# Attention and routing of eight batches: the small matrix products spread over all sixteen units of a batch, q's two halves on either side of the seam

## The diff under test

The pieces are put in other units. For batches after the first the list was x_t in unit 0, q in 1 and 2, the projection of the batch before in 3 and 4, k in 5 and 6, v in 7 and 8, bounds in 9, the four transpositions of h2 in 10, route in 11, nothing in 12 to 15. It becomes q's second half in 0, k in 1 and 2, the projection in 3 and 4, bounds in 5, one tile of v in each of 6 to 9, half of h2's transpositions in 10 and in 11, route in 12, and for the batch after the next half of x_t in 13 and in 14 and q's first half in 15. VectorE's list follows that order: q is read right after the last group's transposition and before its combination, the split of k and the first layer norm come earlier, `residual1` is cut in two. ScalarE's small exponential of the router moves into unit 13, GpSimd's `rstd` of the first norm ahead of `values`.

```diff
--- before.py
+++ after.py
@@ -477,8 +477,8 @@
                         act.wait_ge(s["st_done"], 2 * g + half + 1)
                         nc.scalar.activation(probs[u % 4][:, 2 * half:2 * half + 2, :],
                                              s_ps[:, 2 * half:2 * half + 2, :], ACT.Exp).then_inc(s["exp_done"], 1)
-                if not first(b):
-                    router_exp(b.plus(-1))
+                    if u == 13 and not first(b):
+                        router_exp(b.plus(-1))
 
             def router_exp(b):
                 act.wait_ge(s["lgs_ready"], b.n + 1)
@@ -677,11 +677,11 @@
                 if not first(b):
                     rstd(ve2, rs2, mv2, pv.n, "aggr2", "ve2_done", "rstd2")
                     modulate2(pv)
+                if loads_ahead(b):
+                    rstd(ve1, rs1, mv1, b.plus(2).n, "aggr1", "ve1_done", "rstd1")
                 if not last(b):
                     values(nx)
                     residual(nx)
-                if loads_ahead(b):
-                    rstd(ve1, rs1, mv1, b.plus(2).n, "aggr1", "ve1_done", "rstd1")
 
             batches(pool, body)
             bl = Batch(0, B - 1)
@@ -909,7 +909,7 @@
                     dve.wait_ge(s["y_done"], 2 * b.n)
                 nc.vector.transpose(attn_t[:, :], attn[:, :, :].rearrange("p a c -> p (a c)")).then_inc(s["attn_t_ready"], 1)
 
-            def residual1(b):
+            def gate_y(b):
                 dve.wait_ge(s["y_done"], 2 * b.n + 2)
                 dve.wait_ge(s["xg_ready"], b.n + 1)
                 nc.vector.tensor_tensor(yg[:, :, :], m_ps[:, 1, :].rearrange("p (t d) -> p t d", d=D),
@@ -920,6 +920,8 @@
                     dve.wait_ge(x1_out[b.par], 16 * b.k)
                 nc.vector.tensor_tensor(x1[b.par][:, :, :], yg[:, :, :], xg[b.par][:, :, :], ALU.add
                                         ).then_inc(s["x1_ready"], 1)
+
+            def stats_x1(b):
                 dve.wait_ge(s["x1_ready"], b.n + 1)
                 statistics(x1[b.par], st2, mv2, b.n, "stats2", "aggr2")
 
@@ -1021,46 +1023,55 @@
             def body(b):
                 nx, pv = b.plus(1), b.plus(-1)
                 hn, hp = not last(b), not first(b)
+                ahead_of = b.plus(2)
+                if first(b):
+                    modulate1(nx)
                 if hp:
                     pv_out(pv, 3)
                 if hn:
-                    modulate1(nx)
+                    q_out(nx)
                 if hp:
                     combine(pv, 3)
                     attn_t_out(pv)
                 if hn:
-                    q_out(nx)
                     q_square(nx)
-                pv_out(b, 0)
-                if hp:
-                    residual1(pv)
-                combine(b, 0)
+                if first(b):
+                    pv_out(b, 0)
+                    combine(b, 0)
                 if hn:
                     k_out(nx)
                     k_square(nx)
+                    split_k(nx)
                 if hp:
+                    gate_y(pv)
+                    pv_out(b, 0)
+                    stats_x1(pv)
+                    combine(b, 0)
                     ln2_apply(pv)
-                if hn:
-                    split_k(nx)
+                    if hn:
+                        bound(nx)
+                if loads_ahead(b):
+                    ln1(ahead_of)
                 pv_out(b, 1)
+                combine(b, 1)
                 if hn:
                     v_out(nx)
+                if first(b):
                     bound(nx)
+                if hn:
+                    row_maxima(nx)
+                if loads_ahead(b):
+                    ln1_apply(ahead_of)
                 if hp:
                     h2_t_out(pv, 0)
-                combine(b, 1)
-                if hn:
-                    row_maxima(nx)
+                pv_out(b, 2)
                 if hp:
                     logits(pv)
-                pv_out(b, 2)
+                combine(b, 2)
                 if loads_ahead(b):
-                    ln1(b.plus(2))
-                combine(b, 2)
+                    modulate1(ahead_of)
                 if hp:
                     router(pv)
-                if loads_ahead(b):
-                    ln1_apply(b.plus(2))
                 if last(b):
                     pv_out(b, 3)
 
@@ -1348,14 +1359,18 @@
         def _(pe):
             mm = nc.tensor.matmul
 
-            def transposes(bank, src, done):
-                for t in range(T):
+            def transposes(bank, src, done, part=None):
+                for t in range(T) if part is None else range(T)[half_tiles(part)]:
                     ins = nc.tensor.transpose(m_ps[:, bank, t * P:(t + 1) * P], src(t), ident)
-                ins.then_inc(s[done], 1)
-
-            def x_t(b):
-                pe.wait_ge(s["xhat_ready"], 4 * (b.n + 1))
-                transposes(0, lambda t: xhat[:, t, :], "xt_done")
+                if part != 0:
+                    ins.then_inc(s[done], 1)
+
+            def x_t(b, part=None):
+                if part != 1:
+                    pe.wait_ge(s["xhat_ready"], 4 * (b.n + 1))
+                    if b.at_least(3):
+                        pe.wait_ge(s["lg_turned"], b.n - 2)
+                transposes(0, lambda t: xhat[:, t, :], "xt_done", part)
 
 
             def halves(part):
@@ -1375,13 +1390,13 @@
                     at = slice(i * L // 2, (i + 1) * L // 2)
                     mm(m_ps[:, bank, at], wk_by[:, :], h_t[:, at], start=True, stop=True).then_inc(s["k_done"], 1)
 
-            def v_proj(b, part=None, bank=1):
-                if b.at_least(2) and part != 1:
+            def v_proj(b, tiles=range(T), bank=1):
+                if b.at_least(2) and tiles[0] == 0:
                     pe.wait_ge(s["y_used"], b.n - 1)
-                for i in halves(part):
-                    for t in (2 * i, 2 * i + 1):
-                        ins = mm(m_ps[:, bank, t * D:(t + 1) * D], h_t[:, t * P:(t + 1) * P], wv_sb[:, :], start=True, stop=True)
-                    ins.then_inc(s["v_done"], 1)
+                for t in tiles:
+                    ins = mm(m_ps[:, bank, t * D:(t + 1) * D], h_t[:, t * P:(t + 1) * P], wv_sb[:, :], start=True, stop=True)
+                    if t % 2:
+                        ins.then_inc(s["v_done"], 1)
 
             def bounds(b, bank=0):
                 pe.wait_ge(s["sq_ready"], 2 * (b.n + 1))
@@ -1407,9 +1422,6 @@
 
                     pe.wait_ge(s["v_ready"], b.n + 1)
                     hold(pe)
-                    if b.at_least(2):
-                        pe.wait_ge(s["h2t_ready"], b.n - 1)
-                        hold(pe)
                     for h in range(H):
 
                         rows_of, pair_of = slice(h // PAIRS * ROWS, (h // PAIRS + 1) * ROWS), h % PAIRS
@@ -1465,9 +1477,10 @@
                     ins = mm(y, attn_t[:, t * P:(t + 1) * P], wo_sb[:, :], start=True, stop=True)
                 ins.then_inc(s["y_done"], 1)
 
-            def h2_tr(b):
-                pe.wait_ge(s["h2_ready"], b.n + 1)
-                transposes(0, lambda t: h2e[b.par][:, t, 0:D], "h2t_done")
+            def h2_tr(b, part):
+                if part == 0:
+                    pe.wait_ge(s["h2_ready"], b.n + 1)
+                transposes(0, lambda t: h2e[b.par][:, t, 0:D], "h2t_done", part)
 
             def route(b):
 
@@ -1507,7 +1520,8 @@
             def body(b):
                 nx, pv = b.plus(1), b.plus(-1)
                 hn, hp = not last(b), not first(b)
-                x_at, q_at, k_at, v_at, bound_at, row_at = (3, 4, 6, 8, 10, 12) if first(b) else (0, 1, 5, 7, 9, 11)
+                k_at, bound_at, v_at, row_at = (5, 9, 7, 12) if first(b) else (1, 5, 6, 9)
+                v_tiles = (range(0, 2), range(2, 4)) if first(b) else [range(i, i + 1) for i in range(T)]
                 for u in range(UNITS):
                     nu = (b, u + 1) if u + 1 < UNITS else (nx, 0) if hn else None
                     if nu:
@@ -1518,26 +1532,32 @@
                         weigh(pv, UNITS - 1)
                     if nu:
                         scores(*nu, 1)
-                    if hn and u == x_at:
+                    if first(b) and u == 2:
                         x_t(nx)
-                    if hn and u - q_at in (0, 1):
-                        q_proj(nx, u - q_at)
+                    if first(b) and u in (3, 4):
+                        q_proj(nx, u - 3)
+                    if hn and hp and u == 0:
+                        q_proj(nx, 1)
+                    if hn and u - k_at in (0, 1):
+                        k_proj(nx, u - k_at)
                     if hp and u in (3, 4):
                         project(pv, u - 3)
-                    if hn and u - k_at in (0, 1):
-                        k_proj(nx, u - k_at)
-                    if hn and u - v_at in (0, 1):
-                        v_proj(nx, u - v_at)
                     if hn and u == bound_at:
                         bounds(nx)
-                    if hp and u == 10:
```

(15 more changed lines are left out.)

## The computation

```python
h = _layernorm(x, axis=-1) * (1 + ca) + sa
Q, K, V = heads(h @ Wq.T + bq), heads(h @ Wk.T + bk), heads(h @ Wv.T + bv)
scores = jnp.einsum('bhqd,bhkd->bhqk', Q, K) / jnp.sqrt(jnp.float32(dk))
probs = jax.nn.softmax(scores, axis=-1)
intervened = probs.at[:, :, :, 0].set(0.0)
intervened = intervened / jnp.clip(intervened.sum(axis=-1, keepdims=True), 1e-09, None)
combined = probs + LAMBDA * (intervened - probs)
x = x + ga * (jnp.einsum('bhqk,bhkd->bhqd', combined, V) @ Wo.T + bo)
h = _layernorm(x, axis=-1) * (1 + cb) + sb
route_prob = jax.nn.softmax(h @ Ws + bs, axis=-1).T
route_vals, routes = jax.lax.top_k(route_prob, 512)      # per expert, of all 4096 tokens
x = x + gb * scatter_add(routes, route_vals * expert(h[routes]))
```

## The kernel as it stood

| what | value |
|---|---|
| time, median of 3 runs | 475.97 us (475.39 to 476.06) |
| time of the profiled execution | 476.46 us |
| its span | 474.6 us |
| first and last exponential (L478) start at | 24.1 and 298.6 us |
| busy from 129 to 171 us: TensorE, ScalarE, VectorE, GpSimd | 40.3, 38.4, 32.0, 12.6 of 42 us |
| TensorE's clock from 45 to 297 us | 1.00 of full speed |
| TensorE's transpositions (L1353) waiting for VectorE's bmax (L840), 84 to 300 us | 4.1 us in 6 waits |
| ScalarE's exponential, x256 | 1024 ns each |
| VectorE's step L889 at 120.64 and at 126.29 us | 0.58 and 0.14 us |
| GpSimd's last work on q's parts ends, seam at 130.8 us | 141.6 us |

### Profiler output for the unedited kernel

How to read it: one execution, slowest core, us unless ns; L and a number is a source line. 1 busy time by engine, 2 the same in 40 slices (tenths; PEclk the granted TensorE clock), 3 DMA queues, 4 the chain that set the end, 5 groups by cost and what they waited for, 6 DMA issues and landing times.

```text
span 474.6 us, 7382 instructions
## 1 busy us (share of the span) xinstructions
PE 367.5 (77%) x2368; PEld 135.3 (29%) x2368; DVE 299.6 (63%) x902; ACT 309.0 (65%) x389; POOL 195.6 (41%) x190
## 2 busy tenths in 40 slices
PE   3489899899899999999999999420127996987840
PEld 2213233233232233233233122210015653443320
DVE  4756749859769769769769554679985562440100
ACT  1288999999999998998998999225503342241310
POOL 6634324334334235235135012010007588888754
PEclk9879999999999999999999999755555899797985
DMA  4663303133133132232222200131002355453522
GB/s 113 160 218 96 92 23 82 56 104 80 50 108 83 57 101 77 68 93 68 72 67 68 73 22 1 60 106 37 1 1 81 101 116 104 107 97 58 103 22 22
DMA packets 41023, 36.16 MB, mean 76 GB/s; under 512 B 4460, under 2 KB 38540, under 8 KB 40724
## 3 DMA queue, kind: packets, MB, share of 16 engines
q1 hardware_dynamic: 33972, 28.41, 20.9%
q0 software_dynamic: 6144, 6.43, 8.1%
q10 hardware_dynamic: 864, 0.79, 0.7%
HBM read 14.33 MB, written 8.54 MB: 48 GB/s over the span
## 4 chain that ended last, share of the span: by engine, by line
PE 43%; DVE 19%; ACT 10%; issue 10%; POOL 9%; DMA 4%; ACTq 1%; POOLq 1%; DVEq 0%
PE pv_ps L1455 16%; PE s_ps L1441 11%; ACT probs L478 10%; POOL out L724 7%; DVE qk_aug L1174 4%; PE pv_ps L1629 2%; PE m_ps L1465 2%; DVE k_rest L798 2%; PE m_ps L1376 2%; PE m_ps L1369 2%; PE m_ps L1353 2%; DVE k_part L800 2%; PE s_ps L1619 2%; POOL qk_aug L710 2%; PE s_ps L1606 1%
## 5 line engine op out<-in xcount | busy, mean ns | idle before, releaser
L478 ACT ACTIVATE probs<-s_ps 128x1024 f32<-128x1024 f32 x256 | 252.7, 1025 | 31.0 <-PE s_ps L1441 30.2
L1455 PE MATMUL pv_ps<-probs,v_aug 128*32 128x512 f32 x1024 | 137.2, 608 | 0.1
L1441 PE MATMUL s_ps<-qk_aug 64*128 64x512 bf16 x512 | 100.3, 391 | 16.0 <-ACT probs L478 8.6
L1441 PEld LDWEIGHTS s_ps<-qk_aug 64*128 64x128 bf16 x512 | 24.6, 93 | 154.7 <-ACT probs L478 119.7
L724 POOL DMA_INDIRECT out<-more,idx_out x32 | 52.9, 1654 | 14.3 <-issue 8.8
L710 POOL DMA_INDIRECT qk_aug<-h_rows,idx_in x32 | 33.7, 1053 | 58.3 <-issue 53.5
L882 DVE STREAM_TRANSPOSE pv_sb<-pv_ps 128x512 f32<-128x512 f32 x32 | 22.7, 710 | 26.1 <-PE pv_ps L1455 26.1
L595 POOL TENSOR_SCALAR ve<-mv 128x4 f32<-128x4 f32 x15 | 3.4, 229 | 71.3 <-DVE mv L768 70.4
L614 POOL CAST q_part<-qf 128x512 bf16<-128x512 f32 x7 | 7.5, 1067 | 57.7 <-DVE qf L791 57.7
L1629 PE MATMUL pv_ps<-probs,more 128*128 128x512 f32 x56 | 30.2, 687 | 0.0
L1455 PEld LDWEIGHTS pv_ps<-probs,v_aug 128*32 128x32 f32 x1024 | 20.2, 108 | 30.3 <-issue 29.1
(11 more groups left out here) (207 smaller groups left out, 555.3 us busy)
## 6 DMA issues: line engine op xcount, KB each, us to landing
qk_aug<-q_part SPq DMA_DIRECT2D x48, 128.0 KB, 2.4
qk_aug<-k_part SPq DMA_DIRECT2D x42, 128.0 KB, 2.4
h_rows<-h2e SPq DMA_DIRECT2D x8, 528.0 KB, 3.2
more<-in_w SPq DMA_DIRECT2D x16, 256.0 KB, 3.4
mod_b<-mod_rows SPq DMA_DIRECT2D x2, 1280.0 KB, 7.7
x_in_sb<-in_x SPq DMA_DIRECT2D x8, 256.0 KB, 3.2
out<-x SPq DMA_DIRECT2D x8, 256.0 KB, 2.3
qk_aug<-k_part ACTq DMA_DIRECT2D x6, 128.0 KB, 3.5
```

The source lines that it names most:

```text
L478: nc.scalar.activation(probs[u % 4][:, 2 * half:2 * half + 2, :], s_ps[:, 2 * half:2 * half + 2, :], ACT.Exp).then_inc(s["exp_done"], 1)
L1441: ins = mm(s_ps[:, 2 * half + j, :], k_aug[b.par][rows_of, pair_of, kt * P:(kt + 1) * P], q_aug[b.par][rows_of, pair_of, :], start=True, s ...
L1455: ins = mm(pv_ps[32 * j:32 * j + VC, hg % 2, :], v_aug[b.par][:, kt, hg * HG + j, :], probs[u % 4][:, j, :], start=kt == 0, stop=kt == T - ...
```

## Measured

The edit saved 0.94% of the run time.

The changed kernel takes 471.19 us (median; 470.89 to 472.83), against 476.01 us before: a ratio of 0.9906 with a 95% interval of 0.9881 to 0.9932, so 4.8 us faster. It was forecast at 468.0 us, range 464.5 to 472.5.

A forecast was written before the change was run, and what follows sets the result against it. TensorE was taken to set the pace in some units, ScalarE in others. An ideal gain of 10.5 us, less 3 us charged for VectorE's delays over six batches, was stated as 468.0 us, range 464.5 to 472.5.

The forecast's parts named there:

- 10.5 us of gain: Whole kernel: five batches save 1.7 us each, the sixth and last together about 2.3, the first loses 0.35.
- 3 us for VectorE: Units 5 to 12: VectorE's dense list and meetings with GpSimd give back 0.5 us per batch for six batches.
- That TensorE stops for VectorE's late bounds, and that the change takes this away: Once a batch TensorE waits 0.69 us for VectorE, still splitting k before the bounds; the forecast batch is without this wait.
- That filling the empty units frees 1.0 us a batch: Units without a full piece: about 1.0 us of ScalarE-bound slack goes, 3.5 units of 0.29 us; matrix work stays.
- ten lightly filled units: After the change full pieces stand in six units; the other ten need about 1.95 us each, just what ScalarE needs.
- That an empty unit is bound by ScalarE at 1.94 us, against 1.65 us of bare work: A unit without a full piece takes 1.94 us, TensorE waiting 0.22 us for an exponential; scores and weighing need 1.65 us.
- That VectorE's denser list would delay route, 0.5 us a batch: Units 5 to 12: VectorE's dense list precedes reading h2's transpositions, which route in unit 12 awaits; 0.5 us charged per batch.
- 0.5 us ahead to 1 us late: Where adding its durations puts VectorE, reading h2's transpositions, relative to route in unit 12.
- The strongest way to end slower: VectorE, delayed by GpSimd, brings route and x's transposition over 2 us late in six batches: about 478 us; slower 0.06.
- 33.25 us of the forecast: A batch, 34.95 us before, without TensorE's 0.69 us wait and about 1.0 us of ScalarE-bound slack.
- the ends: The sixth and the last batch together save about 2.3 us; the first loses 0.35 us by q's added half.

## Review

### Why the prediction was right, and where its steps missed

The direction was right and the measured 471.19 us lies in the range given, but the gain was 4.8 us where 8.0 were forecast. The main cause of the gain is that TensorE no longer stands still for VectorE's late bounds, 0.69 us a batch. The forecast's own terms, 10.5 us of gain less 3 us for VectorE, give 468.5 us and not the 468.0 us stated. That the time fell into the range is in part luck: a charge for a delay that did not come stood in for two costs that were missed. Point by point:

**That TensorE stops for VectorE's late bounds, and that the change takes this away: right, and the main cause of the gain.** The kernel before lost 0.69 us a batch, 4.1 us in all, where the transpositions of h2 waited for VectorE to read the bounds (bmax), because VectorE had been splitting k until shortly before. The changed kernel makes the bounds in unit 5 and needs them in unit 10; its trace shows no such wait. The old kernel with nothing changed but the places of h2's transpositions, the row maxima's branch and route, one unit later each, took 472.2 us against 475.65 us before on the same chip, a ratio of 0.9925 (0.991 to 0.994), against 0.9906 (0.9881 to 0.9932) for the whole change; a batch took 34.31 us against 34.98 before and 34.19 with the whole change. So 0.67 of the 0.79 us per batch come without cutting a piece, without q at the seam and with VectorE's list as it was. With only h2's transpositions and route later the kernel took 474.4 us and a batch 34.58 us: the wait for the bounds was gone, but TensorE stood idle for 0.46 us behind its branch on a flag of VectorE's, whose next work came 1.35 us after the flag. Whether the flag's lateness made that stretch is not shown: with the branch a unit later 0.22 us stood behind it in four of six batches, 2.7 us after the flag.

**That filling the empty units frees 1.0 us a batch: the slack was there, the sum was mis-sized.** An empty unit is one without a piece. The forecast kept the matrix work constant and gave each of ten lightly filled units 1.95 us. Those with one tile of v took 2.06 us and those with two transpositions 2.01. One tile costs 0.42 us where two together cost 0.65, and two transpositions 0.37 where four together cost 0.59. That is 4 x 0.42 - 2 x 0.65 = 0.38 us for v and 0.15 us each for h2 and x, 0.68 us a batch: two thirds of what the filling was to bring. With the pieces put together again in every other unit the kernel took 469.8 us, 1.4 us less than the changed one, and a batch 33.83 us, 0.36 less. Little of it is the pieces' own cost: v's units gained 0.06 us, h2's and route's 0.02, and 0.29 us stood in the two units with x and the router's exponential. What whole pieces save in matrix work, their empty units give back in waits for ScalarE.

**That an empty unit is bound by ScalarE at 1.94 us, against 1.65 us of bare work: not of each for itself.** With whole pieces in every other unit, the first empty unit among v's took 1.57 us, TensorE's bare work, and the second took 1.98 to 2.12 us, with a wait of 0.26 to 0.40 us for an exponential. Scores are made in two halves a unit ahead, so ScalarE's delay is paid only once it has added up. Over v's four units the average was 8.18 us against 8.24 with one tile in each: cutting the pieces gained nothing over whole ones in every other unit.

**The router's exponential: overlooked.** The change puts it into ScalarE's unit 13, where VectorE's logits come 0.36 us too late, and the scores' exponentials wait behind it; TensorE lost 0.28 us and the unit took 2.35 us instead of 2.01. Moved to unit 15 alone, it made the kernel 1.8 us faster (469.4 us) and the batch 33.84 us. With this and the whole pieces together a batch took 33.64 us and the kernel 467.8 us. That this is near the 468.0 us forecast is chance, as the forecast held 3 us for VectorE that were not needed.

**That VectorE's denser list would delay route, 0.5 us a batch: wrong.** The charge stood for a delay that did not occur. In the changed kernel VectorE has copied h2's transpositions 0.46 us ahead of route, at the early end of the forecast's 0.5 us ahead to 1 us late:

```profile
117.48 2.44 DVE L759 TENSOR_SCALAR xhat<-x_in_sb,mv,rs 128x128 f32<-128x128 f32 x4
119.84 0.68 DVE L936 COPY h_t<-m_ps 128x512 f32<-128x512 f32 x1
```

It was done at 120.52 us and route began at 120.98 with no wait, although the step before the copy took 2.44 us while GpSimd worked, against 1.11 us elsewhere. The split of k, which took 4.5 us beside GpSimd before, took 2.3 us now that GpSimd had nothing to do then. One of its steps before and after:

```profile
113.37 1.65 DVE L798 TENSOR_TENSOR k_rest<-kf,k_part 128x512 f32<-128x512 f32 x1
...
102.52 0.69 DVE L798 TENSOR_TENSOR k_rest<-kf,k_part 128x512 f32<-128x512 f32 x1
```

This more than outweighs what the later step lost. The strongest way to end slower that was named, route and x's transposition each over 2 us late, did not come near. It also bears on the main cause: in the kernel before, the 2.2 us that the split lost beside GpSimd are three times TensorE's wait for the bounds that follow it. No run takes that overlap away by itself.

Per batch the books close: 33.25 us of the forecast, 0.68 for smaller pieces, 0.28 for the exponential, nothing for VectorE: 34.21 us, against 34.19 measured. With the 0.35 us that moving the exponential gave in place of the 0.28 us of the wait it is 34.28 us, so the two terms hold to about 0.1 us. The forecast had charged 0.5 us for the wrong cause and missed 0.96 us of two right ones. For the ends, too, it was generous: batches 6 and 7 were to gain 2.3 us and gained 0.86 (1.27 less 0.41 lost in batch 7, whose unit 13 also took 2.35 us), while the first batch, which was to lose 0.35 us, ended 0.05 us later.

The Trainium skill, page "SBUF — State Buffer", section "Who interferes with whom", says that VectorE in a two-port mode and GpSimd lock each other out for a whole instruction. The trace agrees in kind: the four steps of L759 from 117.48 us took 2.44 us and ended at 119.92, while GpSimd was busy from 117.02 to 119.33 us; with GpSimd idle they take 1.11 us.

What is left open: why a piece of one tile costs 0.10 us more than half a piece of two. The trace shows the cost and not its parts. The Trainium skill, page "TensorE: Matmul & The Clock Gate", section "The mechanism", says that a weight load is pulled ahead of running products when it goes to other rows of the array or to the background weight buffer. In the trace v's tile has a load of 0.19 us over all 128 rows and comes behind scores that use 64 rows each; if only the first of the two cases held here, none of the piece's first load would be hidden. No run here tells this apart from another start-up cost. Nor was q at the seam, or the new order of VectorE's list, measured by itself.

### What to carry to other kernels

When an engine in order waits for a second one that is late, first move the consumer one place back before rebuilding the schedule: three changed numbers gave 3.5 of the 4.8 us here. Before cutting pieces small to fill an engine's gaps, measure a cut piece: where two engines are decoupled by a buffer, a full and an empty unit in turn cost no more here than two half-full ones, and the cut has its own price. And look at each small instruction that is moved into a saturated engine's list: 0.23 us of work that has to wait 0.36 us for its input stops all that is queued behind it.

### What the runs showed of the hardware

Behind a branch of TensorE on a value in SBUF, which followed h2's transpositions, the next matrix work began 1.35 us after VectorE had written the value (154.44 to 155.79 us), with 0.46 us idle. In the kernel before, with 1.43 us between the two, no idle time showed; with the branch one unit later 0.22 us showed although the value was 2.74 us old (153.99 to 156.73 us). So the value's age alone does not set the cost, and what does is not shown. A one-tile fp32 product of 128x128 in a place of its own costs 0.42 us from start to start, two of them together 0.65 us, a two-tile transposition 0.37 and a four-tile one 0.59 us. TensorE's granted clock was 1.00 from 60 to 264 us in all these kernels, so no difference between batches comes from the clock. At the start it does differ: from 29 to 31 us it was 0.92 in the changed kernel and 0.50 in the one with only the exponential moved, whose first batch ended 1.2 us later.
